# Vision-transformer tower on 8 cores: token rows from memory, another order at the start

**Trace summary.** One profiled execution on the slowest core, in us unless ns is written; L12 is line 12 of the kernel. 1 busy time (PEld: TensorE's weight loads), 2 busy tenths in 40 slices (PEclk: granted clock), 3 DMA queues, 4 the chain that ended last, 5 costly groups with the idle time before them and its releaser, 6 DMA issues.

```text
span 56.1 us, 1775 instructions; the slowest of 8 cores (55.1 to 56.1 us)
## 1 busy us (share of the span) xinstructions
PE 48.3 (86%) x560; PEld 38.2 (68%) x560; DVE 31.6 (56%) x95; ACT 25.9 (46%) x75; POOL 30.7 (55%) x61
## 2 busy tenths in 40 slices
PE   0999999999999989999898999999999997964200
PEld 0999957549874655888696789798899784822100
DVE  1150464056986886777793550393854289766620
ACT  2600000034004037097869978267579954595200
POOL 3997932700972143340899488888890024267600
PEclk9999999999999999999999999999999999999995
DMA  0289899999700000000000000000000000000032
GB/s 0 70 145 219 200 259 243 254 283 267 284 34 6 12 0 0 0 0 0 0 0 12 12 0 0 12 0 0 0 12 0 0 0 0 12 6 0 25 116 82
DMA packets 1711, 3.59 MB, mean 64 GB/s; under 512 B 206, under 2 KB 805, under 8 KB 1702
## 3 DMA queue, kind: packets, MB, share of 16 engines
q1 hardware_dynamic: 1702, 3.47, 23.4%
HBM read 3.16 MB, written 0.31 MB: 62 GB/s over the span
## 4 chain that ended last, share of the span: by engine, by line
PE 50%; DVE 24%; issue 15%; POOL 2%; DVEq 2%; ACT 1%; POOLq 0%; ACTq 0%
PE ps L809 10%; PE ps L748 6%; PE ps L715 6%; PE ps L704 5%; PE ps L614 5%; DVE st L871 5%; PE ps L763 4%; DVE h L920 3%; DVE mv L877 3%; PE ps L736 2%; DVE st L863 2%; POOL rstd L326 2%; PE ps L784 2%; PE ps L729 2%; DVE zscale L985 2%
## 5 line engine op out<-in xcount | busy, mean ns | idle before, releaser
L326 POOL TENSOR_TENSOR rstd<-above,powers 111x1 f32<-111x1 f32 (+1 forms) x9 | 5.0, 555 | 9.7 <-DVE above L886 9.2
L614 PE MATMUL ps<-wraw,xg 128*111 128x256 f32 (+1 forms) x36 | 8.7, 386 | 0.0
L614 PEld LDWEIGHTS ps<-wraw,xg 128*111 128x111 f32 (+1 forms) x36 | 5.9, 172 | 2.1 <-issue 0.9
L395 ACT ACTIVATE musig_t<-ps 2x111 f32<-2x111 f32 (+1 forms) x3 | 0.7, 246 | 13.1 <-PE ps L657 13.0
L809 PE MATMUL ps<-ones 128*128 128x128 f32 x24 | 5.5, 426 | 1.4 <-POOL ones L347 1.4
L704 PE MATMUL ps<-hT,wa 128*128 128x111 f32 (+1 forms) x48 | 6.2, 278 | 0.2 <-ACT KK L411 0.2
L704 PEld LDWEIGHTS ps<-hT,wa 128*128 128x128 f32 x48 | 5.7, 191 | 0.9 <-issue 0.9
L809 PEld LDWEIGHTS ps<-ones 128*128 128x128 f32 x24 | 5.2, 331 | 1.4 <-issue 1.4
L411 ACT ACTIVATE KK<-ps,bkm,consts_sb 128x111 f32<-128x111 f32 (+1 forms) x12 | 4.2, 432 | 2.0 <-PE ps L704 2.0
L936 DVE TENSOR_REDUCE mx<-ps 101x16 f32<-101x592 f32 x4 | 3.1, 775 | 2.4 <-PE ps L736 2.3
L715 PE MATMUL ps<-wa,hT 128*37 128x128 f32 x64 | 4.4, 278 | 0.0
(11 more groups left out here) (116 smaller groups left out, 103.1 us busy)
## 6 DMA issues: line engine op xcount, KB each, us to landing
wraw<-w_proj SPq DMA_DIRECT2D x2, 384.0 KB, 6.1
wa<-w_attn SPq DMA_DIRECT2D x1, 768.0 KB, 10.6
xc<-x_cols SPq DMA_DIRECT2D x2, 333.0 KB, 8.0
wa<-w_attn SPq DMA_DIRECT2D x1, 256.0 KB, 10.7
ft<-ffn_t SPq DMA_DIRECT2D x1, 256.0 KB, 10.5
out<-res SPq DMA_DIRECT2D x2, 112.0 KB, 1.9
xc<-x_cols SPq DMA_DIRECT2D x1, 222.0 KB, 4.2
consts_sb<-consts SPq DMA_DIRECT2D x1, 93.0 KB, 2.3
```

What stands on the lines that cost most here:

```text
L326: ins = pool.tensor_tensor(rstd[n][0:r, t:t + 1], above[n][0:r, t:t + 1], powers[0:r, 1:2], ALU.pow)
L614: mm = pe.matmul(ps[0:PROJ_COLS[t], bank_of["proj", t, 0], 0:D], xg[t][:, k, :], wraw[:, k, :], start=(t > 0 and k == 0), stop=(t == 0 and ...
```

**Starting point.**

| what | before |
| --- | --- |
| time, median of 2 runs | 58.04 us (57.7 to 58.39) |
| time of the profiled execution | 57.68 us |
| its span, slowest core | 56.1 us (cores 55.1 to 56.1) |
| TensorE products busy | 48.3 us, 86% |
| VectorE / ScalarE / GpSimd busy | 31.6 / 25.9 / 30.7 us |
| read from memory | 3.16 MB |
| chain that ended last | TensorE 50%, VectorE 24%, issue 15%, GpSimd 2% |

**Task.**

```python
patches = patches_of(x, 16)                       # (64, 36, 768)
z = layernorm(patches, ln1_g, ln1_b) @ W_proj + b_proj
z = layernorm(z, ln2_g, ln2_b)
h = concat([cls, z], axis=1) + pos_emb            # (64, 37, 256)
y = layernorm(h)
Q, K, V = y @ Wq.T + bq, y @ Wk.T + bk, y @ Wv.T + bv     # 16 heads of 16
s = Q @ K.T / 4 - abs(i - j)                      # causal: j > i left out
h = h + softmax(s) @ V @ Wo.T + bo
y = layernorm(h)
q, qr = int8(y / row_scale), int8(rhs / column_scale)     # absmax / 127
return h + (q @ qr) * row_scale * column_scale
```

**Modification.** The positions, the class token, the second shift and gain are no longer spread over the rows by products on TensorE and copied by ScalarE: they are loaded as rows (`token_rows`, 112 rows of 768 elements), and GpSimd adds two of them. The output bias is loaded as rows too, and its sum and the sums of the output weights move from ScalarE to VectorE. The projection weights come in three loads, and the columns of tile 0 ahead of the constants. The columns of tile 2 are scaled half by ScalarE and half by GpSimd in place of GpSimd alone. The transposes of tile 1 stand before the first centring, the values of block 0 between the first keys and queries, one product of the ones on either side of the last `norm_rows`, and VectorE's list has another order. The copy `qt_evac` still takes a tile in one instruction (`HALVES` is empty).

```diff
     consts = given("consts", [P, N_SMALL + P + N_MASKS])
-    row_vecs = given("row_vecs", [1, 3 * D])
-    token_source = given("token_source", [TOKENS + 2, D + MAXR])
+    row_vecs = given("row_vecs", [1, D])
+    token_rows = given("token_rows", [MAXR, 3 * D])
+    bo_rows = given("bo_rows", [MAXR, D])
...
-    PE_ORDER = ([("proj", 0), ("proj", 1), ("proj", 2), ("ht", 0), ("k", 0), ("q", 0), ("ht", 1), ("v", 0), ("k", 1)]
+    PE_ORDER = ([("proj", 0), ("proj", 1), ("proj", 2), ("ht", 0), ("k", 0), ("v", 0), ("ht", 1), ("q", 0), ("k", 1)]
...
-                + [("wo", 2), ("qt", 0), ("fs", 0), ("qt", 1), ("ff", 0), ("qt", 2), ("ff", 1), ("ff", 2)])
+                + [("wo", 2), ("qt", 0), ("fs", 0), ("qt", 1), ("ff", 0), ("ff", 1), ("qt", 2), ("ff", 2)])
...
+            load_columns(0)
             sp.dma_start(consts_sb[:], consts).then_inc(s_const, 16)
             sp.dma_start(rowv[:], row_vecs).then_inc(s_rowv, 16)
-            load_columns(0)
-            for part in range(2):
-                half = KC // 2
-                sp.dma_start(wraw[:, half * part:half * (part + 1), :].rearrange("p k d -> p (k d)"),
-                             w_proj[:, half * part * D:half * (part + 1) * D]).then_inc(s_wproj[part], 16)
-            sp.dma_start(toks[:], token_source).then_inc(s_toks, 16)
+            for part in range(3):
+                third = KC // 3
+                sp.dma_start(wraw[:, third * part:third * (part + 1), :].rearrange("p k d -> p (k d)"),
+                             w_proj[:, third * part * D:third * (part + 1) * D]).then_inc(s_wproj[part], 16)
             load_columns(1)
+            sp.dma_start(tokr[:].rearrange("p a d -> p (a d)"), token_rows).then_inc(s_tokr, 16)
             load_columns(2)
             sp.dma_start(wa[:, 0:3].rearrange("p w k d -> p (w k d)"), w_attn[:, 0:3 * DC * D]).then_inc(s_wqkv, 16)
             sp.dma_start(wa[:, 3].rearrange("p k d -> p (k d)"), w_attn[:, 3 * DC * D:]).then_inc(s_wo, 16)
+            sp.dma_start(bo[:], bo_rows).then_inc(s_bo_load, 16)
             sp.dma_start(ft[:].rearrange("p k d -> p (k d)"), ffn_t).then_inc(s_ffn, 16)
...
-            def scaled_patches(t):
+            def last_scaled_half():
+                t, half = TILES - 1, KC // 2
                 pool.wait_ge(s_xc[t], 16)
-                pool.tensor_tensor(xg[t][:], xc[t][:], sm[:, G1:G1 + KC].unsqueeze(2).to_broadcast([P, KC, ROWS[t]]),
+                pool.tensor_tensor(xg[t][:, half:, :], xc[t][:, half:, :],
+                                   sm[:, G1 + half:G1 + KC].unsqueeze(2).to_broadcast([P, half, ROWS[t]]),
                                    ALU.mult).then_inc(s_xg[t], 1)
...
+            pool.wait_ge(s_tokr, 16)
+            pool.tensor_tensor(pos[:], tokr[:, 1, :], tokr[:, 2, :], ALU.add).then_inc(s_pos, 1)
+            deviation_of_patches(1)
             root(2, 0)
-            scaled_patches(2)
-            deviation_of_patches(1)
+            pool.wait_ge(s_h, 1)
+            last_scaled_half()
...
+            def first_scaled_half():
+                t = TILES - 1
+                act.wait_ge(s_xc[t], 16)
+                for k in range(KC // 2):
+                    act.activation(xg[t][:, k, :], xc[t][:, k, :], ACT.Copy,
+                                   scale=sm[:, G1 + k:G1 + k + 1]).then_inc(s_xg_half, 1)
...
-            def output_sums():
-                act.wait_ge(s_wo, 16)
-                for c in range(DC):
-                    act.activation(summed[:], wa[:, 3, c, :], ACT.Copy, accum_out=wsum[:, c:c + 1]).then_inc(s_wsum, 1)
-                    act.wait_ge(s_wsum, c + 1)
-            def token_evac():
-                act.wait_ge(s_spread, 1)
-                act.activation(gain[:], ps[0:MAXR, SPREAD_BANK, D:2 * D], ACT.Copy).then_inc(s_gain, 1)
-                act.activation(pos[:], ps[0:MAXR, SPREAD_BANK, 0:D], ACT.Copy).then_inc(s_pos, 1)
-            def bo_evac():
-                act.wait_ge(s_bo_mm, 1)
-                act.activation(bo[:], ps[0:MAXR, BO_BANK, 0:D], ACT.Copy, accum_out=bsum[:]).then_inc(s_bo, 1)
             musig_evac(0)
             sc_evac()
-            token_evac()
+            first_scaled_half()
             musig_evac(1)
-            bo_evac()
+            musig_evac(2)
             ht_evac(0)
-            musig_evac(2)
-            output_sums()
             k_evac(0)
+            v_evac(0)
+            ht_evac(1)
             q_evac(0)
-            ht_evac(1)
-            v_evac(0)
             k_evac(1)
             ht_evac(2)
...
-            def proj(t, part):
+            def proj(t, part, chunks=None):
                 if part == 0:
                     bank("proj", t, 0)
-                    pe.wait_ge(s_xg[t], 1)
+                    if t < TILES - 1:
+                        pe.wait_ge(s_xg[t], 1)
                     if t == 0:
                         pe.wait_ge(s_proj_rows, 3)
-                if t == 0:
-                    pe.wait_ge(s_wproj[part], 16)
-                for k in range(part * KC // 2, (part + 1) * KC // 2):
+                if t == TILES - 1 and part == 1:
+                    pe.wait_ge(s_xg[t], 1)
+                for k in chunks or range(part * KC // 2, (part + 1) * KC // 2):
+                    if t == 0 and k % 2 == 0:
+                        pe.wait_ge(s_wproj[k // 2], 16)
+                    if t == TILES - 1 and part == 0:
+                        pe.wait_ge(s_xg_half, k + 1)
                     mm = pe.matmul(ps[0:PROJ_COLS[t], bank_of["proj", t, 0], 0:D], xg[t][:, k, :], wraw[:, k, :],
                                    start=(t > 0 and k == 0), stop=(t == 0 and k == KC - 1))
                 if t == 0 and part == 1:
                     mm.then_inc(s_proj_const, 1)
+            def ones_products(n, k_bank):
+                for _ in range(n):
+                    pe.matmul(ps[:, k_bank, 0:P], ones[:], ones[:], start=True, stop=True)
...
-                if t == 2:
-                    pe.wait_ge(s_gain, 1)
-                    pe.wait_ge(s_pos, 1)
                 for part in range(2):
                     for k in range(KC // 2):
                         mm = pe.transpose(ps[0:ROWS[t], TURNED_BANK[t][part], k * P:(k + 1) * P],
                                           xc[t][:, part * KC // 2 + k, :], ident[:])
                     mm.then_inc(s_turned, 1)
-            def token_rows():
-                pe.wait_ge(s_toks, 16)
-                pe.matmul(ps[0:MAXR, SPREAD_BANK, 0:D], toks[:, D:], toks[:, 0:D], start=True, stop=True)
-                pe.matmul(ps[0:MAXR, SPREAD_BANK, D:2 * D], ones[0:1, 0:MAXR], rowv[:, D:2 * D], start=True,
-                          stop=True).then_inc(s_spread, 1)
-            def bo_rows():
-                pe.matmul(ps[0:MAXR, BO_BANK, 0:D], ones[0:1, 0:MAXR], rowv[:, 2 * D:3 * D], start=True,
-                          stop=True).then_inc(s_bo_mm, 1)
...
-                if t == 0:
-                    pe.wait_ge(s_bo, 1)
-                if t == 1:
-                    pe.wait_ge(s_gain, 1)
-                    pe.wait_ge(s_pos, 1)
...
-            for _ in range(WARM_UP):
-                pe.matmul(ps[:, SCORE + 3, 0:P], ones[:], ones[:], start=True, stop=True)
+            ones_products(WARM_UP, SCORE + 3)
+            projection_bias()
             turned_rows(0)
-            projection_bias()
             proj(0, 0)
             proj(0, 1)
             norm_rows(0)
-            token_rows()
+            turned_rows(1)
             centre(0)
-            turned_rows(1)
             proj(1, 0)
             proj(1, 1)
+            norm_rows(1)
             turned_rows(2)
-            norm_rows(1)
-            bo_rows()
             centre(1)
             proj(2, 0)
+            proj(2, 1, range(KC // 2, KC - 1))
             ht(0)
+            proj(2, 1, range(KC - 1, KC))
+            ones_products(1, SCORE + 1)
             norm_rows(2)
-            proj(2, 1)
+            ones_products(1, SCORE + 1)
             centre(2)
...
+            def bias_sum():
+                dve.wait_ge(s_bo_load, 16)
+                dve.tensor_reduce(bsum[:], bo[:], AX.X, ALU.add).then_inc(s_bo, 1)
+            def weight_sums():
+                dve.wait_ge(s_wo, 16)
+                dve.tensor_reduce(wsum[:], wa[:, 3], AX.X, ALU.add).then_inc(s_wsum, 1)
...
             patch_moments(0)
             scaled_patches(1)
+            moments(1, 1)
+            variance(1, 1)
             moments(2, 0)
+            patch_moments(1)
             variance(2, 0)
             above_eps(2, 0)
-            moments(1, 1)
-            variance(1, 1)
             gain2(0)
-            patch_moments(1)
             tokens(0)
             moments(3, 0)
             variance(3, 0)
             above_eps(3, 0)
             moments(1, 2)
+            moments(2, 1)
             variance(1, 2)
+            variance(2, 1)
             patch_moments(2)
+            above_eps(2, 1)
             norm3(0)
-            moments(2, 1)
-            variance(2, 1)
```

(94 more changed lines are left out.)

**Forecast.** VectorE was taken to bound the kernel from 12.77 to 27.9 us, TensorE from score block 1 to the output projections. Sum: 58.04 - 1.4 - 0.15, about 56.6 us with a little lost to the loads' crowding; range 55.8 to 57.7.

**Effect.** Run time went down by 1.1%.

The changed kernel took 57.30 us (median of 11 runs, 56.96 to 57.73) against 57.91 us of the kernel before on the same chips (median of 10, 57.58 to 58.47). The ratio is 0.9885, with a 95% interval of 0.9841 to 0.9929: faster by 1.15%, about 0.67 us, where 1.44 us were forecast. It lies in the range of 55.8 to 57.7 us, but not beyond the 2% that had a chance of 0.6. Medians and ranges hold every execution and ratios only the fast ones (in the others a core or a die took longer), so that a ratio can differ a little from the quotient of its medians.

What follows compares the result with a forecast made beforehand.

Steps and rivals of the forecast that it cites:

- spent on tile 1's transposes: Before the first centring: the saving goes to these transposes, 0.91 us; tile 0's second statistics begin near 13.2 instead of 12.77 us.
- projection 1 would then follow at once: Behind the first centring: projection 1 starts without a wait, and centring 1 ends near 17.1 instead of 18.2 us.
- the bias rows: Before the second centring: TensorE no longer has to spread these rows; no size of their own was given.
- the 344 KB of token rows: Strongest way to slower: these loads delay the columns of tiles 1 and 2 by 1.4 us, giving 58.4 us; slower by over 2%: 0.08.
- VectorE sets the pace: From 12.77 to 27.9 us the chain of waits follows VectorE's statistics, gains and additions; shortening this stretch shifts the rest.
- 1.5 to 1.8 us won on VectorE: The last normalized rows are ready this much earlier; score block 1 comes at 29.1 instead of 30.51 us, 1.4 us gained.
- tile 2's first statistics: On VectorE, after centring 1: they start near 16.5 instead of 17.65 us.
- tile 1's rows: On VectorE: tile 1's rows h come near 19.8 instead of 21.57 us.
- queries behind values cost nothing: At the first score blocks: the new order is free, as score 0 still waits for tile 1's keys on TensorE.
- Taking the maximum of tile 2 before its mean: At the kernel's end: this exchange saves some 0.15 us.
- The feed-forward product of tile 1: At the kernel's end: placing it elsewhere moves it off nothing that ends last; no saving counted.

**Why the direction was right and the size twice too large.**

**The main cause.** The kernel is faster because the transposes of tiles 1 and 2 now stand where TensorE would otherwise wait for ScalarE's small copies in front of the first two centrings. (The diff moves both, and the second half of the last projection ahead of the third `norm_rows`; the description of the change names only tile 1's transposes.) From the first to the second centring it takes 4.47 us instead of 5.58. With these transposes alone put back, the changed kernel took 58.48 us, slower than the kernel before at 58.01, with 0.74 and 0.50 us of idle time in front of the two centrings. The loads alone gave 57.98 us against 57.96. They made the room, since the products that spread token and bias rows had stood in those waits; that they are needed is argued from this and not shown, as no run moved the transposes and kept the spreading products. TensorE's new list with the loads, but with the old lists of the other engines, also gave nothing: 5.88 us between the centrings, 1.34 of them waiting for the deviations of tile 1, and 59.87 us in all, with two of the eight cores of its profile at a lower clock for two slices. So neither the loads, nor TensorE's list with them, nor all the rest without the new places of the two transposes has the gain.

**The sum.** From start to start, TensorE's list won 1.11 us from the first to the second centring, lost 0.34 us from there to the third and 0.36 us to the first score products, and won 0.21 us behind them: 0.62 us in all. The two losses are the third and the second step below. Of the 0.34 us, 0.15 stay without a cause, and no run isolates the 0.21 us; the loads alone have 0.08 of them.

**Where it held.** I had forecast that the time saved in front of the first centring would be spent on tile 1's transposes (tile 0's second statistics forecast at 13.2 us, measured 13.17), and that projection 1 would then follow at once, the second centring ending near 17.1 instead of 18.2 us (measured 16.53 + 0.68 = 17.21). The second of these came out partly by luck: I had counted the bias rows as time saved in front of the second centring, but with the loads alone 0.50 us of waiting took their place and the stretch stayed at 5.58 us. It is tile 2's transposes, which I had not named, that fill this wait.

I had also feared that the 344 KB of token rows would delay the columns of tile 1 by 1.4 us. They did not: on average of the eight cores VectorE began to scale these columns at 10.67 us, before at 10.58. But TensorE now turns them ahead of the first centring, and on four of the eight cores it waited 0.30 to 0.46 us for them, as here on core 1:

```profile
10.89 0.88 PE L644 MATMUL ps<-consts_sb,xc 128*111 128x128 f32 x6 [0.46 <-DMA xc<-x_cols]
```

So the first centring starts at 11.66 us on average, before at 11.63, although the small product that turns tile 0's mean and deviation into rows (`norm_rows`) starts 0.22 us earlier.

**What failed, first: "VectorE sets the pace" until 27.9 us.** I had let 1.5 to 1.8 us won on VectorE become 1.4 us at the second of the four score blocks, score block 1. The chain of waits of the kernel before runs through VectorE there. But from 12.77 to 27.90 us TensorE was busy for 14.79 of 15.13 us (VectorE for 11.83), and the one wait for VectorE that its profile lists there is 0.16 us, in front of the transposes of the last normalized rows. These transposes before, and in the changed kernel, where nothing is waited for:

```profile
27.99 0.38 PE L692 MATMUL ps<-consts_sb,hn 111*128 111x111 f32 x2 [0.16 <-DVE hn L926]
```

```profile
27.37 0.41 PE L683 MATMUL ps<-consts_sb,hn 111*128 111x111 f32 x2
```

VectorE's chain did win: the last normalized rows started at 26.43 instead of 27.43 us, 1.0 earlier (tile 2's first statistics came at 17.03 us for 16.5 forecast, tile 1's rows at 20.41 for 19.8, with 0.63 us of waiting for GpSimd's root in front of them instead of 0.40). They were ready at 26.43 + 0.41 = 26.84 us, and TensorE came to them only at 27.37. Score block 1 moved only from 30.51 to 30.11 us, not to 29.1, and in the changed kernel the chain that ended last is 80% TensorE and 2% VectorE. With VectorE's list untouched, other orders moved the time: 58.48 us with the two transposes put back, 56.83 with the queries ahead of the values again.

**Second: "queries behind values cost nothing".** I had forecast this because the first score products still wait for the keys of tile 1 on TensorE. The keys of tile 1 need the turned rows of tile 1, and ScalarE copies those behind 0.79 us of value copies; their transposes were done at 24.37 us (23.96 + 0.41), the copy began at 25.13, and TensorE idled 0.40 us in front of the keys. With the turned rows copied first it takes 0.25 us less from the last centring to score block 0; with queries and values back in their old order 0.39 less, and the kernel took 56.83 us against 57.96. I had followed the dependence on TensorE and not the order of the copies on ScalarE. The Trainium skill (PSUM — Partial Sum Buffer, "Engine vs sequencer instructions") says that ScalarE's queue is strict first in, first out; this trace agrees, as a copy that was ready at 24.37 us started 0.76 us later behind the values.

**Third: a term left out.** The two products of ones (their results are not used) around the last `norm_rows` stood in the diff and not in my sum. They take 0.22 and 0.42 us in the chain, cover a 0.50 us wait for ScalarE in part, and cost 0.19 us: without them the second to the third centring takes 4.59 us instead of 4.78. Whether they give something back by holding the clock up is open (see the last heading).

**The tail.** Taking the maximum of tile 2 before its mean was put at 0.15 us. From the start of the tile's deviation to the start of its scaled rows VectorE takes 1.58 us (48.26 to 49.84) instead of 1.72 (48.72 to 50.44), so the exchange gave what was forecast. But the deviation starts 0.40 us behind the end of the last output projection where it was 0.18, and the profile shows no cause for that. From the first output projection to the last result the kernel takes as long as before (before 53.18 - 43.33 = 9.85 us, after 52.58 - 42.65 = 9.93), so nothing of the term reached the time. The feed-forward product of tile 1, which now stands ahead of the last transposes, doesn't hold them up: they follow the scaled rows by 0.15 us (50.34 - 50.19), before by 0.16 (50.95 - 50.79).

**What to carry to other kernels.**

Before a product is taken out, look whether it stands in a wait: if it does, what it gives is the room, and something else has to be moved into it, together with the lists of the engines that feed it. Where the chain of waits runs through one engine and another has hardly a gap in the same stretch, the chain names only the first, so follow the other's list too. When work is exchanged on one engine, check the order of the copies that take it further.

**What the runs showed that I had not expected.**

The kernel with the loads and TensorE's list alone lost its clock on two of eight cores. The page of one of them, 40 slices of 1.45 us, and its windows of 24 to 27 and 27 to 31 us (busy time by engine, granted clock, share and GB/s of the transfers):

```profile
PEclk9999999999999999985599999999999999999995
```

```profile
24.00:27.00 3.00, 3.00 (x30) 2.76 (x30) 2.34 (x8) 2.51 (x9) 1.10 (x2) 0.77 0.00 0
27.00:31.00 4.00, 4.00 (x59) 3.32 (x56) 2.01 (x5) 2.29 (x7) 3.53 (x8) 0.74 0.00 0
```

Two slices stand at half of full speed, 1.2 of 2.4 GHz. TensorE had idled 1.34 us until 17.39 and 0.50 us until 22.90 before that. Eight products of the keys of tile 1 took 1.86 us where the changed kernel's took 1.12, and from the last centring to score 0 it took 6.69 us (6.66 on the other of the two), on the cores at full clock 5.24 to 5.26. Those six cores have nearly the same gaps, so the gaps alone don't decide it. In each of the four executions of this kernel at least one core had a mean granted clock of 0.953 to 0.959. The Trainium skill (TensorE: Matmul & The Clock Gate, "What's actually happening") names two states of the clock, 1.2 and 2.4 GHz; the slices at 5 tenths agree with the lower. The changed kernel without its ones idled only 0.50 us there and took 5.63 to 5.64 us from the last centring to score 0 on all eight cores of its profile, as with them. In two of its four executions, though, one and two cores had a mean clock of 0.944 to 0.946, where no core of the changed kernel lay under 0.964 in any execution. These two have no trace, so where that clock was lost, and whether the ones prevent it, stays open.
